# A graph network: three buffers for a table's split parts, preparation moved between its batches, and a gate written to PSUM

## The diff under test

Q's split parts get three sets of buffers in place of two. The second rest buffer moves into the part of pick that the first three groups don't use. SyncE loads the first two groups' rows before Q's stores, and VectorE makes the first three picks and the first two pick_t between Q's batches (both stood behind the last store). ScalarE's activation table is loaded before Q's batches. In the convolution VectorE computes the softplus sum before the gate's argument; ScalarE writes the gate's exponential into the PSUM tile of z, over the half that has been read, and VectorE multiplies from there; TensorE's next product into that tile waits for the finished message (msg_ready), where it waited for a signal that VectorE gave just before the multiply (z_read).

```diff
+PARTS = 3
...
-                     for a in (first_dst[:, BP:BP + 3 * BP // 2], scratch[:, 0:3 * BP // 2])]
+                     for a in (first_dst[:, BP:BP + 3 * BP // 2], scratch[:, 0:3 * BP // 2],
+                               scratch[:, 3 * BP // 2:3 * BP])]
...
-        rest = [w[:, Q_WIN:Q_WIN + BP].rearrange("p (m c) -> p m c", m=BATCH), batch_of(scratch, 2)]
+        rest = [w[:, Q_WIN:Q_WIN + BP].rearrange("p (m c) -> p m c", m=BATCH),
+                pick[:, 3:5, :, :].rearrange("p q j c -> p (q j c)")[:, 0:BP].rearrange("p (m c) -> p m c", m=BATCH)]
...
+            load_rows(0, 0)
+            load_rows(1, 1)
             for b in range(RBATCH):
                 sp.wait_ge(q_kept, b + (CREDIT + 1))
-                sp.dma_start(rank_v[:, b * BATCH:(b + 1) * BATCH, :, :], parts_out[b % 2]).then_inc(q_stored[b % 2], 16)
...
-            load_rows(0, 0)
-            load_rows(1, 1)
+                sp.dma_start(rank_v[:, b * BATCH:(b + 1) * BATCH, :, :], parts_out[b % PARTS]).then_inc(q_stored[b % PARTS], 16)
...
+            nc.scalar.preload_act_table_set("natural_log_exp_and_others")
+
+            def first_part(b):
                 act.wait_ge(q_done, b + 1)
-                act.wait_ge(q_stored[s], (b - s) * 8 + 16 * CREDIT)
-                nc.scalar.copy(parts_out[s][:, :, 0, :], ps_b[s]).then_inc(part0_made, 1)
+                act.wait_ge(q_stored[b % PARTS], b // PARTS * 16 + 16 * CREDIT)
+                if b == 2:
+                    act.wait_ge(p_stored[0], 16 * (CREDIT + NBATCH // 2))
+                nc.scalar.copy(parts_out[b % PARTS][:, :, 0, :], ps_b[b % 2]).then_inc(part0_made, 1)
...
-            def gate_of(g):
+            def gate_of(g, z):
+                act.wait_ge(soft_ready, g + 1)
                 act.wait_ge(gate_arg, g + 1)
-                nc.scalar.activation(lg[:, :, 0:FEAT], lg[:, :, 0:FEAT], ACT.Exp).then_inc(gate_ready, 1)
+                nc.scalar.activation(z[:, :, 0:FEAT], lg[:, :, 0:FEAT], ACT.Exp).then_inc(gate_ready, 1)
...
-            nc.scalar.preload_act_table_set("natural_log_exp_and_others")
             log_terms(0, 0)
...
-                pe.wait_ge(z_read, g + (CREDIT - 1))
+                pe.wait_ge(msg_ready, g + (CREDIT - 1))
...
             def take_rest(b):
 
+                if b >= 2:
+                    dve.wait_ge(q_kept, b + (CREDIT - 1))
                 dve.wait_ge(part0_made, b + 1)
...
                 if b:
                     third_part(b - 1)
-            for n in range(2):
-                dve.wait_ge(q_stored[n], 16 * (CREDIT + len(range(n, RBATCH, 2))))
-                dve.wait_ge(p_stored[n], 16 * (CREDIT + NBATCH // 2))
+                if b == 1:
+                    step(v.tensor_copy(iota_conv, iota[:, :]))
+                if b in (2, 3, 4):
+                    make_picks(b - 2, b - 2, iota_conv)
+                if b in (5, 6):
+                    dve.wait_ge(p_stored[1], 16 * (CREDIT + NBATCH // 2))
+                    turn_pick(b - 5, b - 5, 1)
+            for n in range(PARTS):
+                dve.wait_ge(q_stored[n], 16 * (CREDIT + len(range(n, RBATCH, PARTS))))
...
                 dve.wait_ge(logs_ready, g + 1)
+                v.scalar_tensor_tensor(out=lg[:, :, FEAT:F2], in0=z[:, :, FEAT:F2], scalar=0.0, in1=lg[:, :, FEAT:F2],
+                                       op0=ALU.max, op1=ALU.add).then_inc(soft_ready, 1)
                 v.scalar_tensor_tensor(out=lg[:, :, 0:FEAT], in0=z[:, :, 0:FEAT], scalar=0.0, in1=lg[:, :, 0:FEAT],
                                        op0=ALU.min, op1=ALU.subtract).then_inc(gate_arg, 1)
-                v.scalar_tensor_tensor(out=lg[:, :, FEAT:F2], in0=z[:, :, FEAT:F2], scalar=0.0, in1=lg[:, :, FEAT:F2],
-                                       op0=ALU.max, op1=ALU.add).then_inc(soft_ready, 1)
-
-            def messages(g, s):
+
+            def messages(g, s, z):
                 dve.wait_ge(gate_ready, g + 1)
                 dve.wait_ge(soft_ready, g + 1)
-                dve.sem_inc(z_read, 1)
-                v.tensor_tensor(msg[:, s, :, 0:FEAT], lg[:, :, 0:FEAT], lg[:, :, FEAT:F2], ALU.mult).then_inc(msg_ready, 1)
...
+                v.tensor_tensor(msg[:, s, :, 0:FEAT], z[:, :, 0:FEAT], lg[:, :, FEAT:F2], ALU.mult).then_inc(msg_ready, 1)
...
-            step(v.tensor_copy(iota_conv, iota[:, :]))
-            for g in range(3):
-                make_picks(g, g, iota_conv)
-            turn_pick(0, 0, 1)
-            turn_pick(1, 1, 1)
             edge_sum(0, 0)
```

More of the change, by code:

```diff
@@ L142, in build @@
         e, lg = in_group[:, 2], in_group[:, 3]
-        pick_t = scratch[:, 4 * G1:5 * G1].bitcast(BF16).rearrange("p (s j c) -> p s j c", s=2, j=GROUP)
+        pick_t = scratch[:, 3 * BP:3 * BP + G1].bitcast(BF16).rearrange("p (s j c) -> p s j c", s=2, j=GROUP)
         rows = first_dst[:, BP + 3 * BP // 2:BP + 3 * BP // 2 + G1].bitcast(BF16).rearrange(
@@ L237, in build @@
         q_kept = sem("q_kept")
-        q_stored = [sem(f"q_stored_{s}") for s in range(2)]
+        q_stored = [sem(f"q_stored_{s}") for s in range(PARTS)]
         f_staged = sem("f_staged")
@@ L259, in build @@
         z_ready = sem("z_ready")
-        z_read = sem("z_read")
         gate_arg = sem("gate_arg")
@@ L354, in _ @@
                 sp.dma_start(src_table_v[:, b * BATCH:(b + 1) * BATCH, :], rows_out[b % 2]).then_inc(p_stored[b % 2], 16)
-            for b in range(RBATCH):
-                sp.wait_ge(q_kept, b + (CREDIT + 1))
-                sp.dma_start(rank_v[:, b * BATCH:(b + 1) * BATCH, :, :], parts_out[b % 2]).then_inc(q_stored[b % 2], 16)
-            for n in range(2):
-                sp.wait_ge(q_stored[n], 16 * (CREDIT + len(range(n, RBATCH, 2))))
             def load_rows(g, s):
@@ L366, in _ @@
             load_rows(1, 1)
+            for b in range(RBATCH):
+                sp.wait_ge(q_kept, b + (CREDIT + 1))
+                sp.dma_start(rank_v[:, b * BATCH:(b + 1) * BATCH, :, :], parts_out[b % PARTS]).then_inc(q_stored[b % PARTS], 16)
+            for n in range(PARTS):
+                sp.wait_ge(q_stored[n], 16 * (CREDIT + len(range(n, RBATCH, PARTS))))
             def load_group(g, s):
@@ L584, in _, with second_part @@
                     place_ranks(i * 2 + s)
-            def first_part(b, s):
+            nc.scalar.preload_act_table_set("natural_log_exp_and_others")
+            def first_part(b):
                 act.wait_ge(q_done, b + 1)
-                act.wait_ge(q_stored[s], (b - s) * 8 + 16 * CREDIT)
-                nc.scalar.copy(parts_out[s][:, :, 0, :], ps_b[s]).then_inc(part0_made, 1)
-            def second_part(b, s):
+                act.wait_ge(q_stored[b % PARTS], b // PARTS * 16 + 16 * CREDIT)
+                if b == 2:
+                    act.wait_ge(p_stored[0], 16 * (CREDIT + NBATCH // 2))
+                nc.scalar.copy(parts_out[b % PARTS][:, :, 0, :], ps_b[b % 2]).then_inc(part0_made, 1)
+            def second_part(b):
                 act.wait_ge(rest_made, b + 1)
-                nc.scalar.copy(parts_out[s][:, :, 1, :], rest[s]).then_inc(part1_made, 1)
+                nc.scalar.copy(parts_out[b % PARTS][:, :, 1, :], rest[b % 2]).then_inc(part1_made, 1)
             def clear_ranks(b):
@@ L599, in _ @@
                 if b < RBATCH:
-                    first_part(b, b % 2)
+                    first_part(b)
                 if b:
-                    second_part(b - 1, (b - 1) % 2)
+                    second_part(b - 1)
                     clear_ranks(b - 1)
@@ L625, in conv_step @@
                 g = i * CONV_BODY + o
-                gate_of(g)
+                gate_of(g, ps_z[o % 2])
                 if not isinstance(i, int) or g + 1 < GROUPS:
@@ L846, in _ @@
             dve.sem_inc(batch_kept, CREDIT)
-            dve.sem_inc(z_read, CREDIT)
             dve.sem_inc(msg_ready, CREDIT)
@@ L1025, in take_rest, with turn_pick @@
             def take_rest(b):
+                if b >= 2:
+                    dve.wait_ge(q_kept, b + (CREDIT - 1))
                 dve.wait_ge(part0_made, b + 1)
-                v.tensor_tensor(rest[b % 2], ps_b[b % 2], parts_out[b % 2][:, :, 0, :], ALU.subtract).then_inc(rest_made, 1)
+                v.tensor_tensor(rest[b % 2], ps_b[b % 2], parts_out[b % PARTS][:, :, 0, :], ALU.subtract).then_inc(rest_made, 1)
             def third_part(b):
                 dve.wait_ge(part1_made, b + 1)
-                s = b % 2
-                v.tensor_tensor(parts_out[s][:, :, 2, :], rest[s], parts_out[s][:, :, 1, :], ALU.subtract).then_inc(q_kept, 1)
+                out_at = parts_out[b % PARTS]
+                v.tensor_tensor(out_at[:, :, 2, :], rest[b % 2], out_at[:, :, 1, :], ALU.subtract).then_inc(q_kept, 1)
+            def turn_pick(g, s, loads):
+                dve.wait_ge(rows_loaded[s], loads * 16)
+                dve.wait_ge(z_done, g + (CREDIT - 1))
+                v.tensor_scalar(pick_t[:, s, :, :].rearrange("p j c -> p (j c)"), rows[:, s, :], part[:, 0:1], None,
```

(3 more changed lines are left out.)

## The computation

```python
h = maximum(layernorm(x), 0)
for _ in range(3):                         # three hops
    h = segment_sum(h[src] * edge_weight[:, None], dst, 12500)
x = x + h
h = maximum(layernorm(x), 0)
z = concatenate([h[dst], h[src], edge_attr], axis=-1)       # 64 + 64 + 32
msg = sigmoid(z @ Wf + bf) * softplus(z @ Ws + bs)          # the convolution
agg = segment_sum(msg, dst, 12500)
x = x + maximum((agg + h) @ Wm + bm, 0)
```

## Baseline

| | |
|---|---|
| time, median of 3 runs | 16289.21 us (16282.4 to 16319.17) |
| profiled execution: its time, its span | 16317.0 us, 16315.2 us |
| busy: TensorE / VectorE / ScalarE / GpSimd | 59% / 45% / 34% / 73% |
| Q's batches and their stores | about 12146 to 12246 us of the span |
| convolution, first product to last message | about 12253 to 16200 us |

### One profiled run, no edit

How to read it: one execution, slowest core, us unless ns; L and a number is a source line. 1 busy time by engine, 2 the same in 40 slices (tenths; PEclk the granted TensorE clock), 3 DMA queues, 4 the chain that set the end, 5 groups by cost and what they waited for, 6 DMA issues and landing times.

```text
span 16315.2 us, 246361 instructions
## 1 busy us (share of the span) xinstructions
PE 9598.9 (59%) x42864; PEld 5533.0 (34%) x42864; DVE 7347.0 (45%) x18757; ACT 5555.9 (34%) x16754; POOL 11986.4 (73%) x12749
## 2 busy tenths in 40 slices
PE   4555555555555555555555555555566767677777
PEld 2222222223222222222322222222246656566666
DVE  4333333333333333333333333333347777777776
ACT  2333333333333333333333333333334444444443
POOL 6777777776777777777677777777747777777775
PEclk5555555555555555555555555555558888888887
DMA  2111111111111111111111111111126666666664
GB/s 58 26 26 26 26 26 26 26 26 30 26 26 26 26 26 26 26 26 26 29 26 26 26 26 26 26 26 26 26 59 173 170 169 170 170 168 170 168 171 119
DMA packets 1068333, 1021.33 MB, mean 63 GB/s; under 512 B 338285, under 2 KB 847373, under 8 KB 1067387
## 3 DMA queue, kind: packets, MB, share of 16 engines
q0 software_dynamic: 400064, 512.85, 15.3%
q1 hardware_dynamic: 667518, 501.20, 11.0%
q10 hardware_dynamic: 416, 4.43, 0.1%
HBM read 983.79 MB, written 33.60 MB: 62 GB/s over the span
## 4 chain that ended last, share of the span: by engine, by line
POOL 63%; issue 25%; DVE 5%; PE 2%; DMA 2%; DVEq 2%; POOLq 1%; ACT 0%; ACTq 0%; SPq 0%
POOL gathered L413 62%; DVE acc L944 1%; DVE psum L1052 1%; DMA gathered<-src_table,idx 1%; PE psum L711 1%; DVEq L931 1%; DVE scratch L1061 1%; DVE scratch L1074 1%; POOLq L434 0%; POOLq L419 0%; POOLq L418 0%; DVEq L944 0%; PE psum L824 0%; POOLq L420 0%; PE psum L782 0%
## 5 line engine op out<-in xcount | busy, mean ns | idle before, releaser
L413 POOL DMA_INDIRECT gathered<-h_table,idx x9375 | 8911.4, 951 | 2957.6 <-issue 2890.6
L696 PE MATMUL psum<-pick,msg 128*65 128x128 f32 x18750 | 6405.2, 445 | 5388.2 <-ACT msg L526 5192.4
L944 DVE TENSOR_TENSOR acc<-acc,psum 65x128 f32 (+1 forms) x12500 | 3532.9, 283 | 6592.2 <-PE psum L696 5263.2
L526 ACT ACTIVATE msg<-gathered,w 128x64 f32<-128x64 f32 x9375 | 3264.5, 348 | 8040.9 <-DMA gathered<-h_table,idx 8040.6
L696 PEld LDWEIGHTS psum<-pick,msg 128*65 128x65 f32 x18750 | 2760.5, 208 | 9032.4 <-issue 7192.2
L413 POOL DMA_INDIRECT gathered<-src_table,idx x3125 | 2997.3, 959 | 1124.4 <-issue 1011.1
L926 DVE TENSOR_TENSOR pick<-psum,rel 128x640 f32<-128x640 f32 x2500 | 2055.2, 822 | 1278.1 <-issue 1275.9
L780 PE MATMUL psum<-w,scratch 128*128 128x128 bf16 x9375 | 1219.7, 248 | 1149.0 <-DVEq L1067 1110.3
L782 PE MATMUL psum<-w_edge,attr 128*128 128x128 f32 x6250 | 1659.6, 354 | 0.0
L780 PEld LDWEIGHTS psum<-w,scratch 128*128 128x128 bf16 x9375 | 874.1, 113 | 1364.6 <-DVEq L1067 1241.9
L782 PEld LDWEIGHTS psum<-w_edge,attr 128*128 128x128 f32 x6250 | 1178.9, 235 | 0.0
(11 more groups left out here) (130 smaller groups left out, 2097.5 us busy)
## 6 DMA issues: line engine op xcount, KB each, us to landing
w<-dst_by_rank SPq DMA_DIRECT2D x3125, 96.0 KB
gathered<-h_table,idx POOLq DMA_INDIRECT x9375
first_dst<-rel_rows SPq DMA_DIRECT2D x625, 160.0 KB
gathered<-src_table,idx POOLq DMA_INDIRECT x3125
attr<-attr_t SPq DMA_DIRECT2D x625, 80.0 KB
h_table<-h SPq DMA_DIRECT2D x42, 224.0 KB
src_table<-scratch SPq DMA_DIRECT2D x14, 448.0 KB, 2.7
dst_by_rank<-first_dst SPq DMA_DIRECT2D x8, 672.0 KB, 3.6
```

The source lines that it names most:

```text
L413: pool.indirect_dma_start(out=out_ap, out_offset=None, in_=table, in_offset=bass.IndirectOffsetOnAxis(ap=index, axis=0)).then_inc(done, 16)
L526: nc.scalar.activation(msg[:, q % SLOTS, j, 0:FEAT], gathered[:, k, 0:FEAT], ACT.Copy, scale=w[:, bass.ds(t + j, 1)]).then_inc(slot_free, 1)
L696: pe.matmul(ps_sums[q % SLOTS][0:FEAT + 1, j, :], msg[:, q % SLOTS, j, :], pick[:, q, j, :], start=True, stop=True).then_inc(sums_ready, 1)
L944: v.tensor_tensor(to, to, ps_sum[j][0:height], ALU.add).then_inc(sums_added, 1)
```

## Expected

GpSimd's gathers were taken to bound the convolution and the store Q's stage. Saving 43 us in Q and perhaps 2 us behind the last store, which slow stores or picks might take back, gave 16,245 us, range 16,222 to 16,274.

## On the chip

About level: a run takes 0.27% less time than it did.

The kernel after took 16248.75 us (median of 9 runs, 16213.71 to 16258.17) against 16282.40 us before (9 runs, 16279.27 to 16319.17): ratio 0.9973, 95% interval 0.9962 to 0.9983. In a second comparison, on another occasion, it took 16245.0 us against 16310.08 us, ratio 0.9958 (0.9944 to 0.9972). Two traced executions of the kernel before differ by 26.4 us, nearly all of it in the last stage, where TensorE was granted different clocks, so the traces are compared stage by stage.

What follows compares the result with a forecast made beforehand.

Steps and rivals of the forecast that it cites:

- What shortens the stage of Q moves the end one for one, by 43 us: Q's stage, limited by the store: 13 batches from batch 2 on save 3.30 us each, 43 us off the end.
- Picks and row loads leave the path behind the last store, perhaps 2 us: Behind Q's last store: moving picks and row loads off the path gives perhaps 2 us more.
- The reordered formula and the gate in PSUM should bring about nothing: Convolution: GpSimd sets the pace, VectorE's multiply stays near 498 ns, TensorE's delay falls in time it spends waiting; no gain.
- The loop of TensorE and VectorE closing more tightly, +311 us: Convolution: waiting for the finished message adds up to 0.498 us in 625 groups, about 16,555 us; slower by over 0.2%: 0.05.

## Afterwards

### Why the prediction's time was right and its sum was not

**The main cause.** Two parts of the change each give tens of microseconds. In Q's stage the third set of buffers takes away most of the wait for a store: with two sets a batch's first part stood some 4 us until the store of the batch two before had landed. A batch takes 3.39 us in place of 6.66, and the stage, from the convolution's first gather to its 26th (the first that waits for a place in the ring), falls from 110.5 to 67.8 us, 42.7 us. In the convolution the gate in PSUM keeps VectorE's multiply from holding GpSimd's gathers: the stretch from the 26th gather to the last falls from 3916.2 to 3884.8 us, 31.4 us. With the new convolution and its gate put back into SBUF, 21 us of that gain go. About 10 us are given back at the end, since VectorE stays 12 to 19 us behind the gathers. By the traces that is 68 us, with 4 us ahead of the convolution's first gather that did not come again in the second traces. In the first comparison half of it does not show in the medians (33.65 us), in the second nearly all of it does (65.1 us).

**"What shortens the stage of Q moves the end one for one, by 43 us."** Right in mechanism and size. The forecast was 3.36 us a batch, from a loop of first part, rest, third part and store of 6.71 us over two batches; 3.39 us were measured. One reading was off without touching the sum: a first part waited not for the store of the batch just before but for that of the batch two before, which used the same buffers and was the last store issued. With all the work ahead of the convolution changed, and the old convolution, the stage took 69.7 us.

**"Picks and row loads leave the path behind the last store, perhaps 2 us."** Too much. From the landing of the last store to the first edge product the kernel before took 7.4 us and the kernel after 6.6, 0.8 us less. With the three buffers alone, and picks, row loads and table load where they were, the stage was 69.4 us, the same as with them moved. Their work had stood beside the loads of Q's windows, not ahead of them.

**"The reordered formula and the gate in PSUM should bring about nothing."** This is the step that failed. It looked at how long the multiply and the waits of TensorE last, found both off the path, and took the gathers' 959 ns as given. But that was a mean: most gathers take 0.94 us, and those begun 0.04 to 0.34 us into a multiply with two SBUF operands took 1.21 us at the earliest starts and 1.03 at the latest, and ended a fixed 0.81 to 0.82 us after the multiply. GpSimd sets the pace, so each hold was on the path. With the new convolution alone the stretch from the 26th gather to the last was 3882.7 us, where the kernel before had 3916.2; with only its gate put back into SBUF it was 3903.6 us, and gathers were held again by 0.09 to 0.24 us in the mean. So 21 us come from the gate's place and some 13 from the new order and waits, with which fewer gathers begin early in a multiply (44 against 147 at the longest hold). Why these move the starts, and what each of them gives, is not shown.

**The loop of TensorE and VectorE closing more tightly, +311 us**, the strongest way to a slower kernel, did not come. With the new convolution alone a group of VectorE within a round took 5.70 us where it had taken 5.78, measured in the first 60 groups, while VectorE was catching up; and it caught up with the gathers as before.

**What the sum left out at the end.** VectorE's round of ten groups, one pass of its loop, got a second halt of about 1.4 us, beside the one of some 4 us that it had. Three kernels have it, all with the three buffers: the whole change, all but the new convolution, and the buffers alone; the new convolution alone has not, with the gate in either place. So it comes with the work ahead of the loop, not with what the loop computes. With it VectorE runs at about GpSimd's pace (62.7 us a round in the kernel after, in which GpSimd makes 50 gathers at 1.25 us) and never catches up, and from the last gather to the first transpose of the residual there are 25.8 us in place of 16.0. With the old convolution, whose groups take 5.78 us, GpSimd itself stood 18.3 us in all in 21 places. Why the halt comes is open: the profile shows nothing that VectorE waits for there, and nothing was run to move it.

**Why the medians show 33.65 us in the first comparison and 65 in the second.** The last stage takes 27.6 us more when TensorE is granted 1.2 GHz to its end than when its clock rises to 2.4 GHz some 35 us before it (137.6 and 110.0 us in two traces of the unchanged kernel). In the first comparison most times of the kernel before lie in the lower of its two groups and most of the kernel after in the upper of its own. Group against group the difference is about 65 to 70 us (16282 to 16216, 16318 to 16249). That the groups are the last stage's clock is shown by traces for one execution of the upper and one of the lower group of the kernel before; for the other executions it is argued from their times. Why one kernel falls into the lower group more often than the other was not found.

So it was partly luck that the forecast of 16,245 us met 16,249: a gain of 31 us that it did not have was offset by 10 us behind the last gather and, in that comparison, by the last stage's clock. The 44 us that it took off 16,289 were measured as 34 us in one comparison and 65 in the other.

### What to carry to other kernels

When GpSimd's indirect gathers set the pace, look at the spread of their durations and not only at the mean, and set the long ones against VectorE's operations at their start: an operand of VectorE moved to PSUM was worth 21 us here, though VectorE's multiply itself stayed within 7 ns. Two buffers that alternate can serialize when the order of an engine puts the next batch's first step, which waits for a buffer, ahead of this batch's second; count the steps round the loop, as here, where that gave 3.36 us against 3.39 measured. Compare parts by stages of the trace where the times fall into groups that are wider than the gain sought.

### What the runs showed of the hardware that was not expected

- A gather begun 0.04 to 0.34 us after the start of VectorE's multiply with two SBUF operands waits for its end (1.21 us at the earliest starts, 1.03 at the latest, and always 0.81 to 0.82 us from the multiply's end to the gather's). One begun from 0.1 us before to 0.04 us after the start is not held (0.94 us); where it began just after, the multiply took 0.53 to 0.57 us in place of 0.49. With one operand in PSUM none is held by the multiply.
- The multiply itself hardly changed with the gate in PSUM (498 and 492 ns), and the exponential that writes there took 441 ns in place of 470.
- A change in the instructions ahead of a loop gave VectorE a second halt of 1.4 us in 61 rounds of it, with none of the loop's work changed. Its cause is open.
- In the last stage TensorE is busy for 114 of the last 121 us in the first trace of the kernel before, and its granted clock was 1.2 GHz to the end in six of eight traces (137.6 to 150.4 us behind the last gather). In the two others it rose to 2.4 GHz some 35 us before the end (110.0 us). What tells them apart was not found.
- In one execution the gathers of the hops took 953 ns in place of 950 to 951, and the last of the 9375 began 26 to 30 us later than in the other traces, while VectorE's additions (283 ns) and ScalarE's long exponential (737 ns) were unchanged.
